# Small jobs, splits of maxima and the load of x at other steps of a batch in a fused attention and mixture-of-experts kernel

## The chip, the cores and the metric

One NeuronCore of a Trainium2 chip runs the whole program. The metric is device time in microseconds (us) of one launch.

## The reference

The input x is 16 batches of 512 rows of 128 numbers, float32. The first half is causal attention with 16 heads of 8 numbers each, an output projection, a residual and a layer norm; the second a mixture of 8 experts with two taken for each row, a residual and a layer norm:

```
q, k, v = split_heads(x @ Wq + bq), split_heads(x @ Wk + bk), split_heads(x @ Wv + bv)
scores  = einsum('bhqd,bhkd->bhqk', q, k) / sqrt(8), causal, else -10000
ctx     = einsum('bhqk,bhkd->bhqd', softmax(scores), v)
x       = layernorm(x + ctx @ Wo + bo)
top 2 of softmax(x @ gate_w + gate_b), their weights divided by their sum
out_e   = (silu(x @ w1[e]) * (x @ w3[e])) @ w2[e]
x       = layernorm(x + sum over the two experts of weight * out_e)
```

## The kernel before, in words

The attention block (from line 356) works in turns, numbered by `t.c` from -1 to 17. A turn has 16 steps, one for each head. In turn c, batch c (k = 0 in the code) has the scores of its 16 heads computed with queries as rows, only to find each row's maximum. Twelve steps behind (`LAG`) the scores are computed again with keys as rows, in `t_bank`, this time with the maximum subtracted by three more rows of the stacked operand, and ScalarE takes the exponential straight to `probs`. Heads 0 to 3 of batch c come so in steps 12 to 15 of turn c, the others in steps 0 to 11 of turn c+1 (k = -1). The probabilities of four heads are multiplied with v in three pieces in the steps of a group of four that are not its first (`context`, L703, matmuls L722); the third piece takes the diagonal blocks, which GpSimd has masked (`mask`, L577, one for each two heads, at odd steps).

Beside this there are small jobs, each once a turn, that all pass through one PSUM bank, `m_bank`: q and k of batch c+1, v of batch c, the transposes of the maxima's halves (max0 of batch c, max1 of batch c-1), and for batch c-2 the transposes of the context (ctx0, ctx1), `turn`, the output projection `out`, `xturn` and `gate`. The list `MISC` (L77) gives each a slot: TensorE does it at the end of that step, and the engine that empties the bank does so at the front of its next step (`slot == s - 1` at L875 and L1027). Each waits for the one before it to have been taken out of `m_bank`.

Each engine has one queue and works it in order, and the order is written by hand in a `body` of each engine.

- **TensorE (PE)**: in each step the mask matmul L640 (it adds a large negative number above the diagonal), the interleaved scores of both kinds (L655, L660, L666), a piece of context, the small jobs. Three score banks and three `t_bank`s are single buffers: the next step's scores wait until VectorE or ScalarE has read the last step's.
- **VectorE (DVE)**: in each step L910 (diagonal bank), L914 (the bank of long runs), in odd steps L919 (the third). After heads 7 and 15 `split_maxima` (L925) reduces all to row maxima (L939) and cuts each into three bf16 parts (L942 to L949). Its small jobs: ctx0 and ctx1 (L976, L978), `out` (L984) with the statistics (L987, L989), v (L966), gate (L992). `moments` (L1003) stands at step 11.
- **ScalarE (ACT)**: exponentials L803, L806 and in odd steps L810; copies of q, k (L820), of the maxima's rows (L832, then it issues two DMAs, L836), `turn`, `xturn` (L842, L845), the kept context (L858) and four operations of the layer norm (`normalise`, L847). q and k are split into three bf16 parts: part 0 by ACT (L826, at step 3 behind k's copy), the rest by GpSimd (L496, step 4), part 1 by ACT (L880, step 6), part 2 by GpSimd (L500, step 7).
- **GpSimd (POOL)**: masks (L583), x plus the output bias (L597, step 1), those two subtractions, the layer norm's rstd (L607 to L613, step 11), and from turn 13, step 10 on the scatter of the first 11 batches' rows by expert (L242, 88 indirect DMAs, one to two or two to one a step).
- **SyncE's queue (SP)**: the load of x of the next batch (L517), six writes of the parts to DRAM (L537), two times 12 copies from there to the stacks from which the next batch's scores are computed (L546; the first 12 are needed by step 0 of the next turn, the others by step 8), the store of the normed rows (L553), the load of x as rows for the residual (L555).

In turn 13 the routing of the first 11 batches is worked out on VectorE (`ROUTING_SLOTS`). After turn 17 the block ends for all engines, and the experts' block follows (from line 1106): 142 blocks of 128 rows, then the two outputs of each row are gathered and summed. The change leaves it alone.

Of the kernel before, what the change touches and what calls it, by code (L numbers as in the profile page):

```python
# [12 lines left out]
ACT = mybir.ActivationFunctionType  # L13
# [47 lines left out]
ROUTING_SLOTS = {0: (0,), 1: (1, 2), 2: (3, 4), 3: (5, 6), 4: (7, 8), 6: (10,), 8: (12,), 9: (13,), 10: (14,)}  # L61
SCATTER_SLOT = 10
# [293 lines left out]
def attention(nc, ctx, a, x1, logits, arena, both_probs, routing, B):  # L356
# [148 lines left out]
    with nc.Block() as block:  # L505

        @block.sync
        def _(sp):
            def body(t):
# [18 lines left out]
                if t.has(1):  # L528
# [11 lines left out]
                    for half in range(2):  # L540
# [21 lines left out]
        def _(pool):  # L562
# [23 lines left out]
            def body(t):  # L586
                for s in range(H):
# [5 lines left out]
                    if s == 1 and t.has(-2):  # L593
# [200 lines left out]
        def _(act):  # L794
# [16 lines left out]

            def misc(t, name, k):
                count = t.misc_count(name)
                b = t.batch(k)
                if name in ("q", "k"):
                    which = int(name == "k")
                    act.wait_ge(m_ready, count)
                    if which == 0 and (t.steady or t.c + k > 0):
                        act.wait_ge(part3_made, b)
                    act.activation(qk[:, which, :], m_bank[:], ACT.Identity, bias=qk_bias[:, which:which + 1]).then_inc(m_taken, 1)  # L820
                    if name == "k":
                        act.wait_ge(m_taken, count)
                        if t.steady or t.c + k > 0:

                            act.wait_ge(parts_written[t.parity(k - 1)], 16 * 2 * PARTS * (t.half(k - 1) + 1))
                        act.activation(part[0][:], qk[:], ACT.Copy).then_inc(part1_made, 1)  # L826
# [33 lines left out]
            def body(t):  # L860
                for s in range(H):
# [8 lines left out]
                    if s == 0 and t.has(-2):  # L870
                        keep_context(t, -2, NG - 1)
                    if s == HALF and t.has(-1):
                        keep_context(t, -1, s // GROUP - 1)

                    for slot, name, k in MISC:  # L875
                        if slot == s - 1 and t.has(k):
                            misc(t, name, k)
                    if s == 6 and t.has(1):
                        act.wait_ge(rest_made, t.batch(1) + 1)
                        act.activation(part[1][:], rest[:], ACT.Copy).then_inc(part2_made, 1)  # L880
                    if s == 13 and t.has(-2):
                        normalise(t)
# [8 lines left out]
        def _(dve):  # L891
# [9 lines left out]
            def maxima(t, h):  # L901
                b = t.batch(0)
                half, hh = h // HALF, h % HALF
                if not t.steady and (t.c, h) == (0, 0):
                    dve.wait_ge(low_made, 1)
# [6 lines left out]

                dve.wait_ge(s_ready[1], H * b + h + 1)
# [8 lines left out]
                if hh == HALF - 1:  # L922
                    split_maxima(t, half)

            def split_maxima(t, half):  # L925

                b = t.batch(0)
# [3 lines left out]
                if t.steady or t.c > 0:  # L931

                    dve.wait_ge(m_ready, t.before().misc_count("max0") if half == 0 else t.misc_count("max1"))
# [4 lines left out]
                step = 4 * (2 * b + half)  # L938
# [3 lines left out]
                nc.vector.tensor_scalar(pieces[0], m_by_side, -1.0, None, ALU.mult).then_inc(max_step, 1)  # L942
                dve.wait_ge(max_step, step + 2)
# [7 lines left out]
            def misc(t, name, k):  # L951
# [29 lines left out]
                elif name == "out":  # L981
# [4 lines left out]
                    dve.wait_ge(m_taken, count)  # L986
                    nc.vector.bn_stats(stats[:, 0, :], res[:, 0, :]).then_inc(stats_made, 1)  # L987
                    for n in range(1, NT):
                        nc.vector.bn_stats(stats[:, n, :], res[:, n, :]).then_inc(stats_made, 1)  # L989
                elif name == "gate":  # L990
# [5 lines left out]
            def moments(t):  # L996
# [3 lines left out]
                for n in range(NT):  # L1000
                    dve.wait_ge(stats_made, NT * b + n + 1)
                    dve.nop(nofuse=True)
                    nc.vector.bn_aggr(mean_var[:, n, :], stats[:, n, :]).then_inc(mean_made, 1)  # L1003

            def body(t):
                for s in range(H):
# [20 lines left out]
                    for slot, name, k in MISC:  # L1027
                        if slot == s - 1 and t.has(k):
                            misc(t, name, k)
                    if s == 11 and t.has(-2):  # L1030
                        moments(t)
                    for n in LOWER_STEPS.get((t.c - B, s), ()):
                        routing.lower(dve, arena, both_probs, n)
                    if t.has(0):
                        maxima(t, s)
# [442 lines left out]
```

## Time and profile before

| | us |
|---|---|
| median of 3 runs | 1252.11 |
| lowest and highest | 1246.85, 1254.35 |
| the profiled execution, own time | 1253.66 |
| its span, first to last instruction | 1251.9 |
| PE busy in the span | 1008.2 |
| DVE busy | 778.2 |
| ACT busy | 701.8 |
| POOL busy | 517.4 |
| mean granted TensorE clock | 0.928 of 2.4 GHz |

The profile gives for each engine the time in which it worked at anything, and for a stretch of the span how much of it. PE's matmuls are pipelined, so neighbouring records overlap, and some records are missing. Where an engine sat idle, the profile names what it then waited for.

### The profile page before, as it was taken

How to read it: one execution, taken by the hardware profiler on the slowest of the kernel's cores; microseconds unless marked ns; L12 is line 12 of the kernel's file. 1: busy time of each engine (PE TensorE's matmuls, PEld its weight loads, DVE VectorE, ACT ScalarE, POOL GpSimd, SP SyncE). 2: the span in 40 equal slices, each digit the busy share in tenths (PEclk: the TensorE clock that was granted, in tenths of full speed). 3: DMA queues.
4: the chain of work that ended last, by engine and by line, in shares of the span. 5: the costliest groups of instructions: out<-in, count | busy, mean ns of one | idle time of the engine just before them, and what ended most of it. 6: DMA issues, size and time to landing. Idle time of an engine off the chain costs nothing. (4 is left out here: it accounts for less than half of the span.)

```text
span 1251.9 us, 31963 instructions
## 1 busy us (share of the span) xinstructions
PE 1008.2 (81%) x10838; PEld 715.9 (57%) x10961; DVE 778.2 (62%) x1816; ACT 701.8 (56%) x1452; POOL 517.4 (41%) x532
## 2 busy tenths in 40 slices
PE   2888888888888888867788839999999997889700
PEld 0445555555554555534455528999999996778600
DVE  5677888878888888898765237333333335665334
ACT  1167777777777777745656525555555554445400
POOL 1133344443344443426888642720000017775075
PEclk9999999999999999988978559999999999999955
DMA  3822233223332223312315221321111113432122
GB/s 109 338 81 75 87 103 92 67 78 87 95 104 69 74 78 95 103 51 80 101 66 192 73 82 56 96 63 46 47 47 46 48 56 91 108 108 82 51 64 67
DMA packets 100281, 108.21 MB, mean 86 GB/s; under 512 B 16976, under 2 KB 79440, under 8 KB 100176
## 3 DMA queue, kind: packets, MB, share of 16 engines
q1 hardware_dynamic: 91024, 89.20, 23.7%
q0 software_dynamic: 8192, 16.79, 4.5%
q8 instruction: 69, 1.13, 0.4%
q10 hardware_dynamic: 960, 0.79, 0.2%
q14 instruction: 36, 0.29, 0.1%
HBM read 57.96 MB, written 43.78 MB: 81 GB/s over the span
## 5 line engine op out<-in xcount | busy, mean ns | idle before, releaser
L583 POOL TENSOR_SCALAR_AFFINE_SELECT probs<-probs 128x1024 f32<-128x1024 f32 x128 | 140.2, 1095 | 289.2 <-ACT probs L803 288.8
L803 ACT ACTIVATE probs<-t_bank 128x512 f32<-128x512 f32 x256 | 153.1, 598 | 178.3 <-PE t_bank L660 149.1
L1258 POOL DMA_INDIRECT picks<-y_slots,slot x128 | 123.6, 966 | 280.7 <-DMA y_slots<-y_out 204.6
L910 DVE TENSOR_REDUCE partial_max<-s_bank 128x4 f32<-128x512 f32 x256 | 176.0, 688 | 95.2 <-PE s_bank L666 93.1
L660 PE MATMUL t_bank<-arena 51*128 51x128 bf16 (+2 forms) x1792 | 215.9, 251 | 4.5 <-ACT probs L803 2.1
L722 PE MATMUL c_bank<-probs,v_aug 128*32 128x128 f32 (+2 forms) x3584 | 190.2, 339 | 0.0
L914 DVE TENSOR_REDUCE partial_max<-s_bank 128x4 f32<-128x512 f32 x256 | 174.0, 680 | 0.0
L1403 PEld LDWEIGHTS y_bank<-arena,h_t 128*128 128x128 f32 x1136 | 149.9, 193 | 18.5 <-issue 7.2
L1403 PE MATMUL y_bank<-arena,h_t 128*128 x1136 | 152.6, 278 | 2.9 <-ACT h_t L1358 1.5
L666 PE MATMUL s_bank<-arena 48*128 48x128 bf16 x1024 | 106.4, 227 | 59.2 <-DVE partial_max L910 40.1
L806 ACT ACTIVATE probs<-t_bank 128x512 f32<-128x512 f32 x256 | 152.7, 596 | 0.0
L242 POOL DMA_INDIRECT x_slots<-x,slot x128 | 125.7, 982 | 63.2 <-issue 33.4
L655 PE MATMUL s_bank<-arena 48*128 48x384 bf16 (+2 forms) x768 | 141.8, 286 | 6.1 <-DVE partial_max L919 6.1
L1290 DVE TENSOR_TENSOR gated<-silu,h_bank 128x512 f32<-128x512 f32 x142 | 97.4, 686 | 60.3 <-PE h_bank L1390 58.0
L1284 DVE TENSOR_TENSOR x_in_t_lower<-xt_bank,x_in_t_upper 128x128 fp32r<-128x128 f32 x142 | 41.2, 290 | 143.5 <-ACT x_in_t_upper L1363 143.3
L660 PEld LDWEIGHTS t_bank<-arena 51*128 51x128 bf16 x1792 | 115.4, 98 | 23.2 <-issue 5.7
L1353 ACT ACTIVATE y_out<-y_bank 128x128 f32<-128x128 f32 x142 | 39.4, 278 | 156.7 <-PE y_bank L1403 155.7
L1390 PE MATMUL h_bank<-probs,x_in_t_upper 128*128 x284 | 125.7, 443 | 0.0
L722 PEld LDWEIGHTS c_bank<-probs,v_aug 128*32 128x32 f32 x3584 | 93.0, 113 | 43.0 <-issue 27.1
L1390 PE MATMUL h_bank<-probs,x_in_t_lower 128*128 x284 | 113.8, 401 | 0.0
L1390 PE MATMUL h_bank<-arena,x_in_t_upper 128*128 x284 | 112.1, 395 | 0.0
L666 PEld LDWEIGHTS s_bank<-arena 48*128 48x128 bf16 x1024 | 59.9, 97 | 81.1 <-issue 65.7
(156 smaller groups left out, 1707.5 us busy)
## 6 DMA issues: line engine op xcount, KB each, us to landing
parts<-part SPq DMA_DIRECT2D x96, 128.0 KB, 2.4
arena<-parts SPq DMA_DIRECT2D x128, 96.0 KB
x_in<-x_slots SPq DMA_DIRECT2D x142, 64.0 KB
y_slots<-y_out SPq DMA_DIRECT2D x142, 64.0 KB
arena<-parts SPq DMA_DIRECT2D x128, 64.0 KB
x_slots<-probs SPq DMA_DIRECT2D x16, 512.0 KB, 5.5
x_t<-in_x_t SPq DMA_DIRECT2D x16, 256.0 KB, 3.0
arena<-parts SPq DMA_DIRECT2D x128, 32.0 KB
```

The lines of the kernel that those rows point to most:

```text
L242: pool.indirect_dma_start(out=self.x_slots[c], out_offset=bass.IndirectOffsetOnAxis(ap=self.slot[k][:, tile:tile + 1], axis=0), in_=self.x ...
L583: pool.affine_select(out=blocks, in_=blocks, compare_op=ALU.is_ge, fill=0.0, base=0, pattern=[[0, PAIR * NT], [1, P]], channel_multiplier= ...
L655: return pe.matmul(bank[:, at:at + blocks * P], q[:, n * P:(n + 1) * P], k[:, first * P:(first + blocks) * P], start=True, stop=True)
L660: return pe.matmul(bank[:, at:at + blocks * P], k_t[:, n * P:(n + 1) * P], q_t[:, first * P:(first + blocks) * P], start=True, stop=True)
L666: mm = pe.matmul(s_bank[0][:, n * P:(n + 1) * P], q[:, i * P:(i + 1) * P], k[:, i * P:(i + 1) * P], start=False, stop=(n == NT - 1), skip_ ...
L722: mm = pe.matmul(c_bank[STRIP * j:STRIP * (j + 1), first * P:(first + count) * P], v_aug[t.parity(-1)][:, NP * n + g // 2, g % 2, j, :], s ...
L803: act.activation(diagonal, t_bank[0][:], ACT.Exp, scale=SCALE).then_inc(t_taken[0], 1)
L806: act.activation(long, t_bank[1][:], ACT.Exp, scale=SCALE).then_inc(t_taken[1], 1)
L910: nc.vector.tensor_reduce(partial_max[:, half, at, DIAG_CELL::CELLS], s_bank[0][:].rearrange("p (n c) -> p n c", n=NT), AX.X, ALU.max).the ...
L914: nc.vector.tensor_reduce(partial_max[:, half, at, LOW_CELL:LOW_CELL + NT], s_bank[1][:].rearrange("p (n c) -> p n c", n=NT), AX.X, ALU.ma ...
L1390: mm = pe.matmul(bank[:], x[of_x][:], w[of_w][:, bass.ds(e, FF)], start=(n == 0), stop=(n == len(pairs) - 1))
L1403: mm = pe.matmul(y_bank[:, 0:D], h_t[t.parity(-3)][:, f, :], w2[:, bass.ds(before + f * D, D)], start=(f == 0), stop=(f == FC - 1))
```

## The change

The small jobs get new slots, and what VectorE and ScalarE do for them no longer follows from the slot, but stands in two tables, `DVE_PLACES` (ahead of a step's maxima, between the first and the second, or behind them; the second is used by no entry) and `ACT_PLACES` (ahead of a step's exponentials). The split of maxima falls into a cut (L939 and L942 of the kernel before) and a rest (L944 to L949). Statistics and moments stand together ahead of step 11's maxima. part 0 and part 1 go to ACT's steps 6 and 9. On POOL four jobs change step. The load of x for batch c+2 is issued in turn c behind the stack copies. The routing's stages and the scatter come up to two steps later.

```diff
-ROUTING_SLOTS = {0: (0,), 1: (1, 2), 2: (3, 4), 3: (5, 6), 4: (7, 8), 6: (10,), 8: (12,), 9: (13,), 10: (14,)}
-SCATTER_SLOT = 10
+ROUTING_SLOTS = {0: (0,), 1: (1, 2), 2: (3, 4), 3: (5, 6), 4: (7, 8), 7: (10,), 10: (12,), 11: (13,), 12: (14,)}
+SCATTER_SLOT = 12
 MISC = [
-    (0, "q", 1), (1, "max1", -1), (2, "k", 1), (3, "ctx0", -2), (4, "ctx1", -2), (5, "tiles", None),
-    (6, "turn", -2), (7, "ranks", None), (8, "out", -2), (9, "max0", 0), (11, "v", 0), (13, "xturn", -2),
-    (14, "gate", -2),
+    (0, "q", 1), (1, "max1", -1), (2, "k", 1), (4, "ctx0", -2), (5, "ctx1", -2), (6, "tiles", None),
+    (7, "turn", -2), (8, "out", -2), (9, "ranks", None), (9, "max0", 0), (12, "v", 0), (13, "xturn", -2),
+    (15, "gate", -2),
 ]
+BEFORE, BETWEEN, BEHIND = range(3)
+DVE_PLACES = {
+    (0, BEHIND): (("rest1", -1),),
+    (5, BEFORE): (("ctx0", -2),),
+    (6, BEHIND): (("ctx1", -2),),
+    (7, BEFORE): (("tiles", None),),
+    (8, BEFORE): (("cut0", 0), ("rest0", 0),),
+    (8, BEHIND): (("out", -2),),
+    (10, BEFORE): (("ranks", None),),
+    (11, BEFORE): (("stats", -2), ("moments", -2),),
+    (12, BEHIND): (("v", 0),),
+    (15, BEHIND): (("cut1", 0), ("gate", -2),),
+}
+ACT_PLACES = {
+    0: (("keep1", -2),),
+    1: (("q", 1),),
+    2: (("max1", -1),),
+    3: (("k", 1),),
+    6: (("part0", 1),),
+    8: (("turn", -2),),
+    9: (("keep0", -1), ("part1", 1),),
+    10: (("max0", 0),),
+    13: (("norm", -2),),
+    15: (("xturn", -2),),
+}
+XPLUS_STEP, REST_STEP, PART2_STEP, RSTD_STEP = 3, 4, 6, 8
...
-                if t.has(1):
-                    if t.has(-1):
-                        sp.wait_ge(m_ready, t.before().misc_count("v"))
-                    sp.dma_start(x_t[t.parity(1)][:], a["x_t"][t.batch(1)]).then_inc(x_t_loaded[t.parity(1)], 16)
+                if not t.steady and t.c == -1:
+                    load_x_t(t, 1)
...
+                if t.has(2):
+                    if t.has(0):
+                        sp.wait_ge(m_ready, t.misc_count("v"))
+                    load_x_t(t, 2)
                 if t.has(-2):
                     sp.wait_ge(normed, NT * (t.batch(-2) + 1))
...
-                    if s == 1 and t.has(-2):
+                    if s == XPLUS_STEP and t.has(-2):
...
-                    if s == 4 and t.has(1) and t.has(0):
+                    if s == REST_STEP and t.has(1) and t.has(0):
                         find_rest(pool, t)
-                    if s == 7 and t.has(1) and t.has(0):
+                    if s == PART2_STEP and t.has(1) and t.has(0):
                         find_last_part(pool, t)
-                    if s == 11 and t.has(-2):
+                    if s == RSTD_STEP and t.has(-2):
...
+            def maxima(t, h):
...
+                if t.has(0):
+                    diagonal_maxima(t, h)
+                beside(t, h, BETWEEN)
+                if t.has(0):
+                    lower_maxima(t, h)
+                beside(t, h, BEHIND)
...
-                if hh == HALF - 1:
-                    split_maxima(t, half)
...
+            def split_maxima(t, k, half, cut):
...
+                if not cut:
+                    split_rest(m_by_side, rest_by_side, pieces, step)
+                    return
...
+            def beside(t, s, place):
+                for name, k in DVE_PLACES.get((s, place), ()):
+                    if t.has(k):
+                        misc(t, name, k)
```

## Rows read from the trace of the kernel before

**Rows 1.** Stretches of the span: length, each engine's busy time, clock, DMA share, GB/s
```profile
27.40:109.20 81.80, 66.64 (x658) 34.07 (x666) 56.83 (x105) 37.14 (x66) 20.55 (x15) 0.98 0.55 191
109.20:531.50 422.30, 366.57 (x5588) 218.11 (x5676) 346.80 (x728) 312.42 (x594) 172.82 (x165) 1.00 0.29 85
531.50:590.30 58.80, 40.69 (x510) 22.58 (x518) 52.93 (x123) 29.71 (x56) 24.03 (x24) 0.83 0.22 66
590.30:636.20 45.90, 35.88 (x504) 21.68 (x514) 31.10 (x68) 27.22 (x53) 39.42 (x40) 0.90 0.33 100
636.20:746.10 109.90, 78.43 (x871) 47.99 (x875) 50.67 (x110) 57.04 (x111) 78.08 (x84) 0.70 0.32 104
746.10:1251.90 505.80, 413.87 (x2700) 369.26 (x2700) 224.86 (x673) 233.48 (x570) 179.36 (x187) 0.92 0.24 67
```

The busy columns are PE, PE's weight loads (PEld), DVE, ACT, POOL, in this order, each with its count of instructions.

**Rows 2.** The same view, one turn cut at DVE's starts of L910, and its sum
```profile
301.15:302.64 1.49, 0.43 (x10) 0.43 (x13) 1.28 (x3) 0.35 (x1) 0.00 (x0) 1.00 0.00 0
...
319.51:322.21 2.70, 1.87 (x29) 1.02 (x28) 2.67 (x9) 1.20 (x4) 0.45 (x1) 1.00 0.17 46
322.21:323.99 1.78, 1.11 (x16) 0.43 (x13) 1.78 (x4) 0.84 (x2) 0.64 (x1) 1.00 0.61 152
323.99:325.89 1.90, 1.50 (x29) 0.99 (x32) 1.56 (x8) 1.08 (x2) 0.20 (x1) 1.00 0.43 121
...
329.10:330.59 1.49, 0.91 (x15) 0.43 (x13) 1.28 (x3) 1.49 (x4) 0.00 (x0) 1.00 0.22 58
...
335.83:339.54 3.71, 3.34 (x55) 1.71 (x51) 3.44 (x8) 3.46 (x7) 2.33 (x2) 1.00 0.04 11
sum 38.39, PE 33.34 PEld 19.82 DVE 31.52 ACT 28.42 POOL 15.70; mean PE 2.08 PEld 1.24 DVE 1.97 ACT 1.78 POOL 0.98
```

**Rows 3.** Groups of instructions of PE in that turn: busy, mean ns, idle before
```profile
L640 PE MATMUL s_bank<-above,ident 128*128 128x512 bf16 x8 | 3.1, 387 | 1.2 <-DVE partial_max L910 1.2
```

**Rows 4.** Timeline of PE around step 8: start, us, what, count
```profile
317.60 0.39 PE L640 MATMUL s_bank<-above,ident 128*128 128x512 bf16 x1
...
318.58 1.16 PE L765 MATMUL m_bank<-wo,turned 128*128 128x128 f32 x8
```

**Rows 5.** Timeline of DVE behind steps 7, 8 and 15
```profile
318.38 0.32 DVE L939 TENSOR_REDUCE row_max<-partial_max 128x32 f32<-128x160 f32 x1
...
320.70 0.68 DVE L984 TENSOR_TENSOR res<-m_bank,res 128x512 f32<-128x512 f32 x1
...
338.21 0.75 DVE L942 TENSOR_SCALAR max_part<-row_max 128x32 bf16<-128x32 f32 x1
```

**Rows 6.** Groups of instructions of DVE in the eleven turns 109.2 to 531.5
```profile
L942 DVE TENSOR_SCALAR max_part<-row_max 128x32 bf16<-128x32 f32 x22 | 10.3, 466 | 0.8
```

**Rows 7.** Timeline of ACT behind max0
```profile
322.48 0.57 ACT L832 ACTIVATE max_rows<-m_bank 24x512 bf16<-24x512 bf16 x1
323.08 1.52 ACTq L836 DMA_DIRECT2D arena<-max_rows  x2
```

**Rows 8.** Timeline of POOL: a subtraction and x plus the bias
```profile
310.70 2.13 POOL L496 TENSOR_TENSOR rest<-qk,part 128x1024 f32<-128x1024 f32 x1
...
337.65 1.27 POOL L597 TENSOR_TENSOR res<-res,o_bias 128x512 f32<-128x512 f32 x1
```

**Rows 9.** Timeline of SP's queue: writes of the parts, stack copies
```profile
309.05 8.89 SPq L537 DMA_DIRECT2D parts<-part  x6
320.77 11.31 SPq L546 DMA_DIRECT2D arena<-parts  x24
```

**Rows 10.** A stretch of 1 us behind the first 12 stack copies
```profile
329.00:330.00 1.00, 0.42 (x7) 0.13 (x3) 1.00 (x3) 0.94 (x2) 0.00 (x0) 1.00 0.18 53
```

**Rows 11.** Waits, 27 to 112 us: us in total, times, longest
```profile
PE m_bank L741 <- DMA x_t<-in_x_t: 5.4, 2, 3.9
```

**Rows 12.** Timeline of POOL in the last turn
```profile
717.42 1.34 POOL L597 TENSOR_TENSOR res<-res,o_bias 128x512 f32<-128x512 f32 x1 [1.82 <-DMA res<-in_x_rows]
...
737.65 0.96 POOL L242 DMA_INDIRECT x_slots<-x,slot  x1 [0.30 <-issue]
```

More of the change, by code:

```diff
@@ L810, in exps, with first_of_qk @@
                     act.activation(short, t_bank[2][:], ACT.Exp, scale=SCALE).then_inc(t_taken[2], 1)
+            def first_of_qk(name):
+                return name == [other for _, other, _ in MISC if other in ("q", "k")][0]
             def misc(t, name, k):
@@ L817, in misc @@
                     act.wait_ge(m_ready, count)
-                    if which == 0 and (t.steady or t.c + k > 0):
+                    if first_of_qk(name) and (t.steady or t.c + k > 0):
                         act.wait_ge(part3_made, b)
                     act.activation(qk[:, which, :], m_bank[:], ACT.Identity, bias=qk_bias[:, which:which + 1]).then_inc(m_taken, 1)
[L821 to L826, printed above, removed]
+                elif name == "part0":
+                    act.wait_ge(m_taken, max(t.misc_count("q"), t.misc_count("k")))
+                    if t.steady or t.c + k > 0:
+                        act.wait_ge(parts_written[t.parity(k - 1)], 16 * 2 * PARTS * (t.half(k - 1) + 1))
+                    act.activation(part[0][:], qk[:], ACT.Copy).then_inc(part1_made, 1)
+                elif name == "part1":
+                    act.wait_ge(rest_made, b + 1)
+                    act.activation(part[1][:], rest[:], ACT.Copy).then_inc(part2_made, 1)
+                elif name in ("keep0", "keep1"):
+                    keep_context(t, k, 2 * int(name[-1]) + 1)
+                elif name == "norm":
+                    normalise(t)
                 elif name in ("max0", "max1"):
@@ L869, in body @@
                         routing.upper(act, arena, both_probs, n)
[L870 to L876, printed above, removed]
-                            misc(t, name, k)
[L878 to L882, printed above, removed]
+                    for name, k in ACT_PLACES.get(s, ()):
+                        if t.has(k):
+                            misc(t, name, k)
                     kk = 0 if s >= LAG else -1
@@ L921, in maxima @@
                                             ALU.max).then_inc(s_taken[2], 1)
[L922 to L927 removed]
+            def split_maxima(t, k, half, cut):
+                b = t.batch(k)
                 m = row_max[:, half, :, :]
@@ L930, in split_maxima @@
                 pieces = [max_part[:, half, :, :, n, :].rearrange("p n r i -> p (n r) i") for n in range(PARTS)]
-                if t.steady or t.c > 0:
-                    dve.wait_ge(m_ready, t.before().misc_count("max0") if half == 0 else t.misc_count("max1"))
+                step = 4 * (2 * b + half)
+                if not cut:
+                    split_rest(m_by_side, rest_by_side, pieces, step)
+                    return
+                if t.steady or t.c + k > 0:
+                    made = Turn(t.j, t.c + k, t.B, t.steady)
+                    dve.wait_ge(m_ready, made.before().misc_count("max0") if half == 0 else made.misc_count("max1"))
                 dve.wait_ge(s_taken[0], H * b + (half + 1) * HALF)
@@ L942, in split_maxima, with split_rest @@
                 nc.vector.tensor_scalar(pieces[0], m_by_side, -1.0, None, ALU.mult).then_inc(max_step, 1)
+            def split_rest(m_by_side, rest_by_side, pieces, step):
                 dve.wait_ge(max_step, step + 2)
@@ L985, in misc @@
                                             res[:].rearrange("p n d -> p (n d)"), ALU.add).then_inc(m_taken, 1)
-                    dve.wait_ge(m_taken, count)
-                    nc.vector.bn_stats(stats[:, 0, :], res[:, 0, :]).then_inc(stats_made, 1)
-                    for n in range(1, NT):
+                elif name == "stats":
+                    dve.wait_ge(m_taken, t.misc_count("out"))
+                    for n in range(NT):
                         nc.vector.bn_stats(stats[:, n, :], res[:, n, :]).then_inc(stats_made, 1)
+                elif name == "moments":
+                    moments(t)
+                elif name[:3] == "cut" or name[:4] == "rest":
+                    split_maxima(t, k, int(name[-1]), name[:3] == "cut")
                 elif name == "gate":
@@ L1026, in body @@
                         nc.vector.tensor_tensor(o_bias[:], t_bank[0][:, 0:D], o_bias[:], ALU.add).then_inc(bias_folded, 1)
[L1027 to L1031, printed above, removed]
+                    beside(t, s, BEFORE)
                     for n in LOWER_STEPS.get((t.c - B, s), ()):
                         routing.lower(dve, arena, both_probs, n)
-                    if t.has(0):
-                        maxima(t, s)
+                    maxima(t, s)
                     if t.has(None):
```

13 lines of the change are left out of this document (10 added, 3 removed).

## The prediction, made before the changed kernel was run

> **What bounds the kernel now.** I read the long stretches first [rows 1]. A first stretch of 81.8 us holds turns 0 and 1, eleven turns take 422.3 us (38.39 us each, alike to 0.02 us), turn 13 (routing) 58.8, turn 14 45.9, the rest of attention up to the experts' first load 109.9, the experts 505.8. The change touches attention only, so the eleven alike turns carry the answer. In them no engine is full: of 38.39 us PE is busy 33.3, DVE 31.5, ACT 28.4, POOL 15.7. The three score banks and three `t_bank`s are single, so PE cannot run a step ahead of DVE or ACT: a turn costs the sum over its steps of whichever side is longer there.
>
> So next I cut one turn (301.15 to 339.54) at DVE's starts of L910, one stretch a step [rows 2]. PE's idle time in a stretch is its length less its busy time: 1.06 us in step 0, 0.83 in 8, 0.67 in 9, 0.40 in 10, 0.58 in 12, 0.37 in 15; over all 16 it is 5.05. About 1.2 of it is not real: 8 of the 16 mask matmuls L640 have no record [rows 3], and each leaves a hole of about 0.15. The six steps above hold 3.91 us, nearly all that is real, and DVE is near full in most of them. The timeline of DVE says with what [rows 5]: after step 7 a split of maxima (318.38 to 319.51, 1.13 us), straight after step 8 `res` and the statistics (320.70 to 322.21, 1.5 us), after step 15 the second split, 1.7 us, since its L942 takes 0.75 and not 0.18 us.
>
> **The change part by part, for one alike turn.** PE's work is the same in sum, about 34.4 us: scores 0.98 a step (mask start to the next group, 317.60 to 318.58 [rows 4]), context pieces about 0.8, 0.8 and 1.0 (four of each), and the small jobs, of which v, out, q, k and gate are 1.0 to 1.1 each and the transposes 0.3 to 0.6.
> (a) The split after step 15 becomes a cut (two operations, 0.7 us) there and a rest (three, 0.6 us) behind step 0's maxima, and gate moves from slot 14 to 15, so PE has 1.99 + 1.0 in step 15 and 0.98 + 1.05 in step 0 against DVE's 2.6 and 1.8. PE is the longer side in both: the idle 1.06 + 0.37 = 1.43 goes. The first matrix of maxima (slot 1) is needed 2 us after the rest is done, so its move costs nothing.
> (b) Statistics and moments (0.95 + 0.36) leave steps 9 and 11 for the front of step 11. DVE has 1.8 + 1.3 (split 0, with its 0.13 wait) in step 7, 1.2 + 0.6 in 8, 1.8 in 9: 6.7 us; PE's steps 7 to 9 are 2.57 + 2.07 + 2.08 = 6.7. The idle 0.83 + 0.67 + 0.40 = 1.90 goes there. ACT is late next: behind max0 it runs L832, issues two DMAs (1.52 us) and only then the exponential PE needs [rows 7]: 0.1 + 0.60 + 1.56 + 0.60 + 0.06 = 2.9 us from the end of PE's transposes, where PE has 0.98 + 0.79 + 0.32 = 2.1. So 0.8 to 1.1 us comes back before step 11; I take 1.0. The statistics' 1.3 us lie in that hole.
> (c) v moves from slot 11 (PE 3.08 in step 11, then 0.98 in step 12 with DVE behind by v's copies) to slot 12, copied behind step 12's maxima: 0.58 goes. ctx0, ctx1, turn move a step; their DVE parts (0.73 us) meet steps where PE has 1.6 to 2.6, and nothing is due sooner than a step later. I leave 0.4 for small waits on `t_bank` releases.
> Sum: 1.43 + 1.90 + 0.58 - 1.0 - 0.4 = 2.5 us a turn, a turn of 35.9. Bounds: 1.5 (ACT's hole 1.5 us and one more of 0.5) and 3.2 (the DMA issue wholly covered); eleven turns give 27.5 (16 to 35).
> (d) On POOL x_plus moves from step 1 to 3. At 337.65 it ran under the slow L942, which ended 0.04 us after it [rows 5, 8]; over the alike turns L942 has a mean of 466 ns in 22 [rows 6], which is that pair again and again, the other split 0.18. I count that 0.57 us inside (a). The Trainium skill (SBUF — State Buffer, Who interferes with whom) says that a `tensor_scalar` able to use DVE's two-port mode and a GpSimd operation exclude each other whole, and the trace agrees. If instead 0.75 were the second half's own price, step 15's DVE side would be 3.3 us against PE's 3.0 and the sum 0.3 a turn, 3 us in all, smaller.
> (e) part0 (L826) goes from ACT's step 3 to 6, part1 (L880) from 6 to 9, so POOL waits at its steps 4 and 6 with masks queued behind, and SP's writes and stack copies come later. By my step sums (11.0 us to step 5's maxima, then its exponentials and the copy, 1.06) part0 is made 13.2 us into the turn, L496 (2.13 us [rows 8]) ends 15.3; part1, behind step 8's exponentials (from 18.1), the context copy (0.6) and its own 1.06, 20.1; L500 22.2; the mask queued behind it 23.4, wanted by PE's step 11 at 25.1. SP then has two writes, 1.2; their landing, 2.8 (from the sixth write's end to the first copy [rows 9]); 12 of the 24 copies, 5.4 to 5.7; the last one landing 2.8 after issue, where the DMA share dips to 0.18 at 329 [rows 10]: 34.6 us. Step 0 wants them at 35.5. So the cost is nothing, with 0.9 us to spare; it was 10 us before. A skill page (DMA: Bandwidth & Descriptors, Anatomy of one DMA) gives a fixed part of about 2.0 us; by that estimate the last copy lands at 33.8, with 1.7 to spare.
> (f) x's load is the same job: in SP's queue it moves before two transfers, no more, though named a turn ahead, and PE waited for x twice only, at the start [rows 11], where its place is unchanged. Nothing. It waits for v of slot 12, long made when SP gets there; x1 and res behind it arrive by 7 us into the next turn, and x_plus at step 3 is where they are wanted.
>
> **The other turns.** Turns 0 and 1 have no context or half the small jobs: 0.4 + 1.6. Turn 13 is full on DVE (52.9 of 58.8) and keeps that work: 1 (-2 to 3). Turn 14 has 24 scatters at 1.27 us on POOL and is stretched by it; rstd at POOL's step 8 instead of 11 lets it and turn 15 end about 5 us sooner together, then POOL itself (masks behind scatters) is the bound. Against that the scatter starts two steps later: three fewer in turn 13, and two of 88 left for after the last turn. In the last turn x_plus waited for a load until 717.42 and the last scatter was issued at 737.65 [rows 12]; the experts begin 8.5 us behind it, at 746.1 [rows 1]. Now rstd waits for moments with nine scatters behind it plus two, against three: by POOL's queue 6 us later. Net -1 (-6 to 5).
> Total 0.4 + 1.6 + 27.5 + 1 - 1 = 29.5 us. The profiled execution took 1253.66 us around a span of 1251.9, 1.5 above the median 1252.11; I set it against the median: 1223 us.
>
> **The rivals.**
> R1, late stacks: (e)'s chain becomes the turn. For: only 0.9 us to spare, two unknown landings. Against: the dip. Each us beyond the spare adds 1 to a turn; 2 late gives 35.9 + 1.1 and a gain of 15 in the alike turns, in all 1235; 3 late 1246.
> R2, late masks: POOL stands at its step 6 for part1 and the mask for step 11 is queued behind. 1.7 us to spare; if it is 1 late, 11 us back, 1234.
> R3, slower: R1's chain with the stack copies slowed by the second half's copies now issued right behind them. It decides from 34.6 + 3.8: then a turn is 38.8 and all is lost; 6 us late gives 41.0, 1252 + 2.6 x 11 = 1281. Against: the first 12 copies stood ahead of the other 12 before as well, which started at once (24 in 11.31 us [rows 9]).
> R4, the change does not do what it says: max0 and max1 keep slots 9 and 1 and ACT's steps 10 and 2, so no row of maxima comes sooner; and if the idle only wanders to ACT, 1248.
>
> Chances: forecast with turns of 35.2 to 36.5 (1211 to 1230) 0.70; R1 0.14; R2 0.07; R3 0.04; R4 0.05. About 1% (12.5 us) is what a measurement here tells from no change. Faster by over 1%: the forecast, most of R1 (0.09) and all of R2: 0.86. Within: 0.10. Slower 0.04. Range 1211 to 1240.
>
> **What would show it.** Alike turns of 35.9 us with PE busy as before; L942 0.18 us in both halves; a wait of PE of about 1 us for ACT's L803 behind max0, no wait on stack copies at step 0; L826 ending near 13 us into a turn; turn 14 shorter, turn 15 longer; the last scatter further behind the last rstd. It is wrong if PE waits at step 0 for DMA, or in step 11 for POOL, or if step 10's hole exceeds 1.5 us.

## The result, and the profile after

The changed kernel takes **1280.64 us** (median of 4 runs, 1273.55 to 1282.18) against 1249.48 for the kernel before (median of 4, 1245.86 to 1254.35): a ratio of 1.023, 95% interval 1.018 to 1.028. It is slower by 31 us; the prediction said 1223, with 1211 to 1240 as its range and 0.04 on slower. The profiled execution took 1273.55 us, its span is 1271.6 against 1251.9, so 19.7 us of the loss stand in the traces compared here.

From the page of the changed kernel, how long each engine was busy:

```profile
PE 1010.7 (79%) x10838; PEld 715.5 (56%) x10961; DVE 772.2 (61%) x1816; ACT 703.0 (55%) x1452; POOL 517.4 (41%) x532
```

The engines have as much to do as before. What the kernel lost is waiting. The long stretches of the changed kernel answer to [rows 1] one by one (turns 0 and 1, the eleven alike turns, turn 13, turn 14, the rest of attention, the experts):

```profile
27.50:106.30 78.80, 64.04 (x656) 33.08 (x664) 55.47 (x102) 35.98 (x64) 19.30 (x14) 1.00 0.54 190
106.30:543.90 437.60, 375.07 (x5587) 222.01 (x5676) 338.64 (x727) 313.23 (x594) 172.13 (x165) 0.95 0.28 81
543.90:610.30 66.40, 42.07 (x516) 22.31 (x520) 55.83 (x122) 29.70 (x56) 23.37 (x23) 0.82 0.24 72
610.30:649.20 38.90, 33.07 (x510) 19.86 (x514) 31.15 (x67) 28.61 (x54) 32.49 (x33) 0.99 0.36 109
649.20:765.40 116.20, 75.95 (x872) 46.33 (x875) 51.18 (x113) 57.12 (x111) 87.60 (x93) 0.71 0.31 103
765.40:1271.60 506.20, 414.25 (x2700) 369.68 (x2700) 224.87 (x673) 233.54 (x570) 179.36 (x187) 0.91 0.24 67
```

Against before: 3.0 less, 15.3 more, 7.6 more, 7.0 less, 6.3 more, 0.4 more, in sum 19.6. The alike turns went from 38.39 to 39.78 us, and their clock from 1.00 to 0.95.

Two steps and the sum of the alike turn that begins at 258.67, cut at DVE's starts of L950 (L910 before), same columns:

```profile
258.67:264.70 6.03, 2.69 (x19) 0.95 (x15) 1.76 (x6) 1.77 (x3) 0.00 (x0) 0.85 0.50 166
...
295.76:298.72 2.96, 2.80 (x60) 2.30 (x57) 2.48 (x6) 2.06 (x4) 1.09 (x1) 1.00 0.50 151
sum 40.05, PE 34.15 PEld 20.08 DVE 30.78 ACT 28.57 POOL 15.65; mean PE 2.13 PEld 1.26 DVE 1.92 ACT 1.79 POOL 0.98
```

Step 0 is 6.03 us long where it was 1.49 [rows 2], with PE busy for 2.69 of it and all other engines for under 1.8. Step 15 is shorter as meant, 2.96 against 3.71. The waits of the eleven alike turns, by what was waited for (us in total, times, longest), name the cause in one row:

```profile
PE m_bank L774 <- DMA x_t<-in_x_t: 33.7, 11, 4.3
```

PE waits for the load of x before q, at step 0, once in every turn; before, it did so only twice behind its first load, near the start [rows 11]. SP's queue shows where that load stands (start, us, what, count), over one turn at full clock and one later:

```profile
198.51 10.25 SPq L566 DMA_DIRECT2D parts<-part  x6
210.67 9.64 SPq L575 DMA_DIRECT2D arena<-parts  x24
220.36 0.36 SPq L538 DMA_DIRECT2D x_t<-in_x_t  x1
...
276.38 10.27 SPq L566 DMA_DIRECT2D parts<-part  x6
288.52 11.32 SPq L575 DMA_DIRECT2D arena<-parts  x24
299.88 0.36 SPq L538 DMA_DIRECT2D x_t<-in_x_t  x1
```

And PE's timeline at q of four turns, with the wait in brackets:

```profile
185.79 1.10 PE L774 MATMUL m_bank<-x_t,wq 128*128 128x512 f32 x2 [1.93 <-DMA x_t<-in_x_t]
223.29 1.10 PE L774 MATMUL m_bank<-x_t,wq 128*128 128x512 f32 x2 [2.21 <-DMA x_t<-in_x_t]
262.24 1.46 PE L774 MATMUL m_bank<-x_t,wq 128*128 128x512 f32 x2 [3.34 <-DMA x_t<-in_x_t]
302.77 2.04 PE L774 MATMUL m_bank<-x_t,wq 128*128 128x512 f32 x2 [3.83 <-DMA x_t<-in_x_t]
```

In the alike turns q starts 2.9 to 3.4 us after the load was issued (220.36 to 223.29, 299.88 to 302.77). The load is issued when the 24th stack copy has been, and those copies come later than before because part 0 and part 1 are made three steps later. Between, on ACT and POOL:

```profile
275.29 1.07 ACT L861 ACTIVATE part<-qk 128x1024 bf16<-128x1024 f32 x1
276.44 2.14 POOL L524 TENSOR_TENSOR rest<-qk,part 128x1024 f32<-128x1024 f32 x1 [4.09 <-ACT part L861]
281.94 1.07 ACT L864 ACTIVATE part<-rest 128x1024 bf16<-128x1024 f32 x1
283.09 2.14 POOL L528 TENSOR_TENSOR part<-rest,part 128x1024 bf16<-128x1024 f32 x1 [3.46 <-ACT part L864]
```

This is a **closed loop**, and its length is the turn: from q (262.24) to part 0 (275.29) 13.05 us, part 0 to the end of the sixth write (286.65) 11.36, to the first copy 1.87, 24 copies and the load's issue 11.36, the load's landing 2.89: 40.53 us from one q to the next. The same sum from 185.79 to 223.29, a turn at full clock, is 37.50: its copies take 9.64 us, and q to part 0 is 11.63 (part 0 there starts at 197.42).

Whether the turn ends up above or below the old one depends on two more parts of the loop, the clock and the pace of the copies. Turns 3 to 5, at full clock and with 24 copies in 9.4 to 9.6 us, take 37.2 to 37.9 us, still less than the 38.39 before, so there the wait only takes back most of what the other moves gain. In turns 6 to 12 a stretch at half clock, 1.2 GHz instead of 2.4, comes with each wait, the copies take up to 11.3 us, and the turns 39.8 to 41.5. Such a stretch of turn 6 and one of turn 10:

```profile
262.80:266.20 3.40, 3.40 (x25) 1.10 (x24) 1.50 (x3) 2.16 (x4) 0.74 (x1) 0.51 0.06 22
...
423.30:430.10 6.80, 6.31 (x38) 2.51 (x40) 2.08 (x4) 2.85 (x5) 2.32 (x2) 0.50 0.22 60
```

### The profile page after: what moved, and what is told of

It is laid out like the page before. It is cut to its first block and busy times, and to the rows that moved or that the text cites. A ratio compares the mean times of both kernels' runs of the same rounds, so it can differ in the third digit from the quotient of the medians.

```text
span 1271.6 us, 31964 instructions
## 1 busy us (share of the span) xinstructions
PE 1010.7 (79%) x10838; PEld 715.5 (56%) x10961; DVE 772.2 (61%) x1816; ACT 703.0 (55%) x1452; POOL 517.4 (41%) x532
## 5 line engine op out<-in xcount | busy, mean ns | idle before, releaser
L950 DVE TENSOR_REDUCE partial_max<-s_bank 128x4 f32<-128x512 f32 x256 | 176.6, 690 | 137.6 <-PE s_bank L699 136.6
L693 PE MATMUL t_bank<-arena 51*128 51x128 bf16 (+2 forms) x1792 | 210.9, 254 | 0.4 <-ACT probs L836 0.2
```

The source lines that it names most:

```text
L693: return pe.matmul(bank[:, at:at + blocks * P], k_t[:, n * P:(n + 1) * P], q_t[:, first * P:(first + blocks) * P], start=True, stop=True)
L950: nc.vector.tensor_reduce(partial_max[:, half, at, DIAG_CELL::CELLS], s_bank[0][:].rearrange("p (n c) -> p n c", n=NT), AX.X, ALU.max).the ...
```

## The experiments

The theory, A: the load of x behind late stack copies makes the loop above, and without it the new steps give about what was forecast. Against it B: something else in the new order costs the time at step 0 (the split's rest there, or the copies' own delay), and C: the tables themselves gain little, so the forecast's terms were wrong too. Step and turn lengths below are differences of DVE's starts of the diagonal maxima, means over the eleven alike turns (39.78 us in the changed kernel).

**e1, the load alone moved.** The changed kernel, with x's load issued between the two halves of the stack copies.

```diff
+            def load_next_x(t):
+                if t.has(0):
+                    sp.wait_ge(m_ready, t.misc_count("v"))
+                load_x_t(t, 2)
...
                     for half in range(2):
+                        if half == 1 and t.has(2):
+                            load_next_x(t)
...
-                if t.has(2):
-                    if t.has(0):
-                        sp.wait_ge(m_ready, t.misc_count("v"))
-                    load_x_t(t, 2)
+                if t.has(2) and not t.has(1):
+                    load_next_x(t)
```

> The changed kernel with one edit: x of batch c+2 is loaded between the two halves of the stack copies (12 copies, x, 12 copies), not behind all 24. Theory A (x's load, issued behind the late stack copies, is all that went wrong: PE's q at slot 0 waits for it, and the half clock in the steps behind that wait is its follow-up): the load lands about 6 us sooner, q waits for nothing, the alike turns take 35.9 us, no half clock in them, and the whole about 1221 us (1250 less 3 in turns 0 and 1, 27 in the eleven, plus 2 in turn 13). Theory B (the stack copies themselves are late, or the order of the jobs holds another wait as long): the wait moves to the stack copies or stays, turns of 39 us or more, over 1260.

Measured: 1217.31 us (1216.77 to 1217.6), ratio 0.974 (0.969 to 0.979). So one DMA's place in a queue is worth 5% of the kernel. SP's queue in one of its turns, then two of its stretches (the alike turns with the last 8 us of turn 1, and turn 13) and the sum of one alike turn:

```profile
292.24 10.30 SPq L571 DMA_DIRECT2D parts<-part  x6
305.16 4.70 SPq L582 DMA_DIRECT2D arena<-parts  x12
309.90 0.36 SPq L538 DMA_DIRECT2D x_t<-in_x_t  x1
310.30 6.25 SPq L582 DMA_DIRECT2D arena<-parts  x12
```

```profile
95.00:490.90 395.90, 366.31 (x5715) 221.08 (x5800) 345.72 (x740) 317.44 (x605) 174.35 (x167) 1.00 0.33 93
490.90:554.40 63.50, 40.96 (x516) 22.28 (x518) 56.12 (x122) 29.32 (x56) 23.29 (x22) 0.81 0.25 74
...
sum 35.27, PE 32.65 PEld 19.70 DVE 30.78 ACT 28.33 POOL 15.65; mean PE 2.04 PEld 1.23 DVE 1.92 ACT 1.77 POOL 0.98
```

The load is issued at 309.90 and q starts at 314.77, 4.9 us later, where 2.9 suffice. The clock is 1.00 through, no wait of PE for x or for the stack copies is left in the alike turns, and a turn is 35.25 us, where 35.9 was expected: 4.5 less than in the changed kernel, in steps 0 and 1 (5.87 to 1.85, 2.59 to 1.95). The last copies, now later by the load's 0.4 us, hold nothing up. That is A. B falls, and so does C, since the turn is 3.1 us shorter than before the change.

**e2, the cause of the lateness removed instead.** The changed kernel with part 0 and part 1 at ACT's steps 3 and 6 and POOL's last subtraction at step 7 again; x's load stays behind all copies.

```diff
-    3: (("k", 1),),
-    6: (("part0", 1),),
+    3: (("k", 1), ("part0", 1)),
+    6: (("part1", 1),),
...
-    9: (("keep0", -1), ("part1", 1),),
+    9: (("keep0", -1),),
...
-XPLUS_STEP, REST_STEP, PART2_STEP, RSTD_STEP = 3, 4, 6, 8
+XPLUS_STEP, REST_STEP, PART2_STEP, RSTD_STEP = 3, 4, 7, 8
```

> The changed kernel with parts 0 and 1 of q and k made at ACT's steps 3 and 6 and the last part by POOL at step 7, as before the change; x stays behind all 24 copies. Theory A, with its second half (the copies are late because part 0 and part 1 were moved three steps): all of SP's queue comes 7 us sooner, q waits for nothing, turns of 36 to 36.7 us (ACT's copies now stand in steps with k and before exponentials that PE wants, up to 0.7 us), 1221 to 1230 us. Rival (x's place in the queue alone is wrong, not the parts' delay): q still waits 2 us or more, over 1250.

Measured: 1229.66 us (1226.16 to 1231.55), ratio 0.985 (0.980 to 0.989), turns of 35.87. The other remedy works as well: step 0 is 1.85 us. It is 0.62 us a turn behind e1: 0.82 at steps 3 to 5 (2.70, 2.11, 2.05 against 2.24, 1.93, 1.87), of which step 10 gives 0.20 back (2.63 against 2.84). So the late parts are a gain of 0.62 a turn by themselves; the prediction had counted none. ACT's step 3, which no longer holds two jobs, is the likely reason.

**e3, the late parts in the kernel before.** Its x load stands behind the copies too, and behind the store and the load of rows.

```diff
-                        act.activation(part[0][:], qk[:], ACT.Copy).then_inc(part1_made, 1)
...
+                    if s == 6 and t.has(1):
+                        act.wait_ge(m_taken, t.misc_count("k"))
...
+                        act.activation(part[0][:], qk[:], ACT.Copy).then_inc(part1_made, 1)
-                    if s == 6 and t.has(1):
+                    if s == 9 and t.has(1):
```

> The kernel before with part 0 made at ACT's step 6 and part 1 at step 9, nothing else. Theory A: the same loop (q, part 0, part 1, stack copies, x's load, q) closes here too and is longer than in the changed kernel, since x stands behind x1 and res as well (1.2 us) and steps 6 to 8 are 1.3 us longer: alike turns of about 43.7 us, 1300 to 1312 us. Rival (the new order of the small jobs is what hurts): within 1% of 1250.

Measured: 1284.96 us (1282.04 to 1287.06), ratio 1.028 (1.022 to 1.033), turns of 41.1 us. From its waits in the alike turns and SP's queue:

```profile
PE m_bank L741 <- DMA x_t<-in_x_t: 28.8, 11, 4.0
```

```profile
300.50 10.25 SPq L546 DMA_DIRECT2D arena<-parts  x24
310.79 0.51 SPq L553 DMA_DIRECT2D x<-ctx_n  x1
311.35 0.59 SPq L555 DMA_DIRECT2D res<-in_x_rows  x1
311.99 0.47 SPq L517 DMA_DIRECT2D x_t<-in_x_t  x1
```

The late parts alone turn the kernel before into one as slow as the changed one, by the same wait. The direction was expected, the size was not: 2.7 us a turn more, where 5.3 were expected (43.7, and 1300 us or more in all).

**e4, the load's new place in the kernel before.** Two transfers sooner and named a turn ahead, all else as it was.

```diff
-                if t.has(1):
-                    if t.has(-1):
-                        sp.wait_ge(m_ready, t.before().misc_count("v"))
-                    sp.dma_start(x_t[t.parity(1)][:], a["x_t"][t.batch(1)]).then_inc(x_t_loaded[t.parity(1)], 16)
+                if t.c == -1:
+                    load_x_t(t, 1)
...
+                if t.has(2):
+                    if t.has(0):
+                        sp.wait_ge(m_ready, t.misc_count("v"))
+                    load_x_t(t, 2)
                 if t.has(-2):
                     sp.wait_ge(normed, NT * (t.batch(-2) + 1))
```

> The kernel before with x's load where the changed kernel has it, behind the stack copies and before the store of x1 and the load of res. Both theories: the load was issued 6 us before PE's q wants it and has landed; no change, 1250 us, turns of 38.39. If the place by itself cost (its wait for v of the same turn holds SP), over 1260.

Measured: 1252.02 us, ratio 1.000 (0.997 to 1.002), turns of 38.40. Nothing, as the prediction's (f) said of the load's own edit. So the late parts are what costs, and they cost only through the load that stands behind them in SP's queue, at its old place (e3) as at its new one. The new place does no harm: the next run shows that the old one would be worse.

**e12, the load two transfers later in the changed kernel**, behind the store and the load of rows, as it stood before. It tests the closed loop by its length.

```diff
-                if t.has(2):
-                    if t.has(0):
-                        sp.wait_ge(m_ready, t.misc_count("v"))
-                    load_x_t(t, 2)
                 if t.has(-2):
...
                     sp.dma_start(res[:], a["x_rows"][t.batch(-1)]).then_inc(x_rows_loaded, 16)
+                if t.has(2):
+                    if t.has(0):
+                        sp.wait_ge(m_ready, t.misc_count("v"))
+                    load_x_t(t, 2)
```

> The changed kernel with x's load behind the store of x1 and the load of res, 1.2 us further back in SP's queue. Theory A says that the wait is part of a closed loop (q, part 0, part 1, copies, x's load, q of the next turn), so that each us in SP's queue ahead of x adds one to every turn: alike turns 1.2 us longer (about 40.9 on the mean of turns 3 to 12), 13 us in all, 1290 to 1297 us, and the share of half clock goes up. Rival (q waits for a load that is late by a fixed time, whatever is ahead of it): no change, 1281.

Measured: 1300.56 us (1295.55 to 1303.42), ratio 1.039 (1.036 to 1.043), turns of 41.6 against 39.8. The queue in front of the load is 1.2 us longer (0.51 and 0.59 and what lies between), and the turn 1.8; over turns 3 to 12, for which 40.9 was expected, it is 41.8. Its waits:

```profile
PE m_bank L774 <- DMA x_t<-in_x_t: 49.5, 11, 5.7
```

The rest can be found by cutting both loops at the same points, as means over the alike turns. From the first copy to the load's issue it is 11.5 us against 10.3, from q to part 0 13.4 against 13.1, from the load's issue to q 3.4 against 3.1, and the other two pieces agree within 0.1. The second has to do with the clock: a stretch at half clock comes with the wait in every turn here, in the changed kernel not in its turns 3 to 5. Why x lands 0.3 us later was not tried. That a delay put into the queue comes back whole in each turn is the closed loop.

**The terms of the sum, one by one, in the kernel before.** e5: x_plus on POOL at step 3 instead of 1 (`s == 3` for `s == 1`). e6: the statistics L987 and L989 from behind `out` to the front of `moments` in step 11. e7: `(12, "v", 0)` for `(11, "v", 0)`. e8: the second split's last three operations behind step 0's maxima. The core of e6 and e8:

```diff
+                dve.wait_ge(m_taken, t.misc_count("out"))
+                for n in range(NT):
+                    nc.vector.bn_stats(stats[:, n, :], res[:, n, :]).then_inc(stats_made, 1)
...
+                    if s == 0 and t.has(-1):
+                        rest_of_half1(t)
```

> The kernel before with x plus the output bias on POOL's step 3 instead of 1, nothing else. Term (d) of the prediction: L942 of the second half no longer meets L597 and takes 0.18 us; step 15 is 0.57 us shorter, the alike turns 37.8 us, the whole 6 us (0.5%) less. Rival: 0.75 us is that half's own price, L942 stays at 0.75, no change.

> The kernel before with the statistics of the layer norm made ahead of step 11's maxima, straight before moments, instead of behind out. Term (b) read alone: steps 8 to 10 lose 1.9 us and ACT's hole behind max0 gives back 1.0, so 0.9 us a turn and 10 us in all. Rival: v is still at slot 11, DVE starts step 11 late by the statistics and PE's 3.08 us of step 11 come behind it, so all comes back in steps 10 and 11: turns of 38.4, no change. By the step sums the rival is likelier (steps 8 to 11 now 9.66 us, then 9.59).

> The kernel before with v at slot 12 instead of 11, nothing else. Term (c): the hole of 0.58 us in step 12 goes, steps 11 to 14 are 0.6 to 0.8 us shorter, alike turns of 37.6 to 37.8 us, the whole 7 to 9 us (0.6%) less. Rival: the hole moves to the next pair of steps, no change.

> The kernel before with the last three operations of the second half's split made behind the next turn's step 0, x plus bias still at POOL's step 1. Term (a) without the lock and without gate's move: step 15 is 0.6 us shorter and PE's idle in step 0 goes down by as much, alike turns of 37.8, 6 us less in all; L942 stays at 0.75. Rival: the rest in step 0 holds step 1 by the same 0.6 us, no change.

| | us | ratio (95%) | alike turn, against 38.39 | where |
|---|---|---|---|---|
| e5 | 1246.11 | 0.996 (0.994 to 0.998) | 37.83 | step 15: 3.71 to 3.14 |
| e6 | 1252.71 | 1.000 (0.999 to 1.002) | 38.41 | step 8: 2.70 to 1.80, step 10: 1.90 to 2.64 |
| e7 | 1240.24 | 0.990 (0.987 to 0.993) | 37.42 | step 11: 3.20 to 2.09, step 12: 1.49 to 2.09 |
| e8 | 1243.99 | 0.994 (0.992 to 0.997) | 37.73 | step 15: 3.71 to 3.05 |

The group of L942 in the alike turns of e5 (busy us, mean ns, idle before), which was 466 ns [rows 6]:

```profile
L942 DVE TENSOR_SCALAR max_part<-row_max 128x32 bf16<-128x32 f32 x22 | 4.0, 182 | 0.8
```

e5 and e8 came out as expected, e7 gained more (37.42 where 37.6 to 37.8 was expected), and e6 went its rival's way. Moving POOL's x_plus away took the whole 0.57 us, as (d) had said: in e8, which leaves x_plus where it was, the same line keeps a mean of 453 ns. Steps 8 and 10 of a turn of e6:

```profile
358.04:359.84 1.80, 0.96 (x21) 0.60 (x20) 1.80 (x4) 0.29 (x2) 0.00 (x0) 1.00 0.03 5
...
361.63:364.25 2.62, 1.60 (x31) 0.89 (x28) 2.35 (x11) 1.08 (x2) 0.19 (x1) 1.00 0.53 136
```

What step 8 gives, step 10 takes: ACT is busy 1.08 of 2.62 us, since it issues two DMAs behind max0's rows (1.5 us, as in [rows 7]) before the next exponential, and while it does, PE has nothing to run.

**e9, e10, e11: turn 13 and turn 14, on top of e1.** e9 puts `ranks` at slot 7, the later routing stages at steps 8, 9, 10 and the first scatter at slot 10; e10 spreads the scatters otherwise; e11 does both.

```diff
-ROUTING_SLOTS = {0: (0,), 1: (1, 2), 2: (3, 4), 3: (5, 6), 4: (7, 8), 7: (10,), 10: (12,), 11: (13,), 12: (14,)}
-SCATTER_SLOT = 12
+ROUTING_SLOTS = {0: (0,), 1: (1, 2), 2: (3, 4), 3: (5, 6), 4: (7, 8), 7: (10,), 8: (12,), 9: (13,), 10: (14,)}
+SCATTER_SLOT = 10
...
-SCATTERS = ((2, 1), (2, 1), (2, 1), (1, 1), (1, 1))
+SCATTERS = ((2, 1), (1, 1), (2, 1), (2, 1), (1, 1))
```

> Run e1 (x between the halves, 1217 us) with the routing's ranks at slot 7 behind turn, read by DVE ahead of step 8's maxima, the later routing stages and the scatter's start two steps sooner, as before the change. Turn 13 took 63.5 us in e1 against 58.8 before the change. Theory C (the routing's places cost it: DVE waited 2.4 us around ranks, which holds max0 back, and stands full in step 12): turn 13 about 60 us, and three scatters sooner (3.8 us of POOL's queue in the end), 1210 to 1214 us. Rival (all of it is DVE's port held by POOL's subtractions and masks, which now lie under the splits: 3 us more of DVE busy time): turn 13 stays at 62 or more, 1213 to 1218 by the scatter's gain alone.

> Run e1 with 16 scatters instead of 24 in turn 14 and 24 instead of 16 in turn 16 (86 in the turns as before). Theory D (POOL's scatters stretch turn 14, 39.5 us against 35.3, and in turn 16 POOL has some 9 us of waits to put them in): turn 14 about 35.5, the experts' first load 4 to 8 us sooner, 1209 to 1213 us. Rival (POOL's queue is full from turn 13 to the block's end, so what is not done in turn 14 comes back): 1217.

> Both edits of e9 and e10 on e1. If both gains are there and add: 1203 to 1209 us; if POOL's queue decides either way, no less than the better of the two.

Measured: e9 1216.74 us, ratio 0.972 (0.969 to 0.975); e10 1219.55, 0.975 (0.971 to 0.978); e11 1212.45 (1211.35 to 1212.81), 0.968 (0.965 to 0.971). Turns 13 and 14 and the rest of attention, first of e9, then of e11 (e1: 63.5, 39.5, 115.8):

```profile
490.00:551.10 61.10, 43.32 (x524) 23.27 (x520) 54.16 (x121) 29.31 (x55) 21.06 (x21) 0.80 0.24 71
551.10:595.80 44.70, 37.27 (x518) 21.23 (x516) 33.56 (x66) 28.88 (x54) 38.32 (x39) 0.93 0.36 110
595.80:708.90 113.10, 79.46 (x879) 47.75 (x875) 49.79 (x113) 57.23 (x111) 83.83 (x89) 0.70 0.31 103
```

```profile
491.10:551.20 60.10, 43.77 (x523) 23.21 (x518) 53.29 (x122) 29.29 (x56) 21.45 (x21) 0.80 0.27 77
551.20:588.00 36.80, 34.43 (x522) 19.69 (x516) 32.76 (x67) 28.91 (x55) 32.26 (x32) 1.00 0.33 98
588.00:703.70 115.70, 80.00 (x873) 47.90 (x873) 49.33 (x114) 56.98 (x111) 89.24 (x95) 0.68 0.33 109
```

All three gained less than expected (1210 to 1214, 1209 to 1213, 1203 to 1209 us). e9 takes 2.4 us out of turn 13, and turn 14 gives 5.2 back; more scatters before its masks on POOL (38.32 us busy against 33.07 in e1) are the likely reason. e10 takes 2.7 out of turn 14 (36.8), and turn 13 (64.5, 1.0 more) and the rest of attention (119.2, 3.4 more) give it back, as its rival said. Only the two together keep both: the experts begin at 703.7 us, against 709.7 in e1. e11 is the fastest kernel of the study; that it beats e1 rests on intervals that just overlap (0.965 to 0.971, 0.969 to 0.979), on its four runs (1211.35 to 1212.81 us against 1216.77 to 1217.6) and on the 6 us between the traces.

## Why the prediction failed

**(f), the load of x: wrong, and it decides the case.** The prediction costed the load by its own move, "before two transfers, no more", and by PE having waited for x twice only. The first half was right, as e4 shows. What was left out is that (e) moves everything in SP's queue that stands behind part 2, and the load is in that queue behind all 24 copies. In the kernel before it was issued at 333.33 us, and q began at 338.05, ahead of the turn's end at 339.54 [rows 2]:

```profile
333.33 0.46 SPq L517 DMA_DIRECT2D x_t<-in_x_t  x1
...
338.05 1.12 PE L741 MATMUL m_bank<-x_t,wq 128*128 128x512 f32 x2
```

With 2.9 for the landing, 1.8 us were to spare before q, and behind q PE was idle for another 1.4. The first copy stands 19.6 us into the turn there [rows 2, 9] and 25.8 us into it in e1 (305.16, turn start 279.34): 6.2 us later, in a turn that is 3.1 us shorter. That is more than the spare, whatever the load's own place. The words "a turn ahead" name the batch. The instruction is issued at the end of the turn that precedes its use, as it was before.

**(e), the late parts: its own chain right, followed to the wrong end.** The first 12 copies did come in time for step 0, as the prediction reckoned; no wait for them stands in the traces. It stopped at the 12th copy. Carried on with its own numbers, the 12th copy is issued at 34.6 - 2.8 = 31.8 us into the turn, 12 more take 5.7, and the load, issued at 37.5, lands 2.9 later, at 40.4. q, where x is in time, starts 0.15 us into its turn (e1), so q to q is 40.2 us. The alike turns measured 39.8. That these are so near is partly luck: the prediction had 2.8 us from the sixth write to the first copy, where most turns have 1.8 to 1.9, and no half clock, without which three loops took 37.2, 37.5 and 39.0 us. The prediction's estimate of 33.8 goes by the 2.0 us that the Trainium skill (DMA: Bandwidth & Descriptors, Anatomy of one DMA) gives for a DMA that GpSimd issues; the copies are issued by SP, and no wait here shows when they land. R3 had the stack copies as the mechanism, a turn of 41.0 and 1281 us in all. That this total was the one measured is luck, since PE doesn't wait for the copies; its chance of 0.04 was for another thing. Of the signs given for a failure, "PE waits at step 0 for DMA" is the one that came.

**The alike turn without the load: right in sum, not in its terms.** e1 has 35.25 us where 35.9 was forecast. Against before its steps 0 to 2 are 0.34 longer (the rest of the split has moved there), 3 to 6 1.01 shorter, 7 to 10 equal, 11 to 14 1.71 shorter, 15 0.75 shorter. Term by term:
- (a) and (d): 1.43 was forecast for steps 15 and 0. Step 15 gave 0.75, steps 0 to 2 took 0.34 back, and gate's leaving gave step 14 0.89 (2.66 in e7, 1.77 in e1). Together 1.30. L942 at 0.18 us is confirmed by e5. The Trainium skill (SBUF — State Buffer, Who interferes with whom) has the two-port `tensor_scalar` and a GpSimd operation exclude each other whole, and e5's 182 ns where 466 stood agrees.
- (b): 1.90 less ACT's 1.0 was forecast, 0.9 net. e6 gave 0.0: 0.91 less in step 8, 0.74 more in step 10 and 0.16 more in step 11. The statistics stood in step 8 alone. In step 9 DVE is busy for all of its 1.78 us with the step's own three maxima [rows 2], and e6 left that length as it was; the 0.67 of PE's idle time there could not be won by this move.
- (c): 0.58 was forecast for v's move, 0.97 measured by e7. The step that v leaves loses 1.11, the one it enters gains 0.60, and the two behind it lose 0.32 and 0.15.
- (e): what e1 has over e2 was not forecast at all: 0.82 in steps 3 to 5, most of the 1.01 in steps 3 to 6, and 0.62 net.
So (b) and (c) were mis-sized and an uncounted gain made up for it; that the sum is within 0.7 us of the forecast is partly luck.

**Turns 0 and 1:** 2.0 was forecast; 3.0 in the changed kernel, 6.3 in e1 (75.5 against 81.8).

**Turn 13: wrong.** A gain of 1 (-2 to 3) was forecast. It is 7.6 longer, and 4.7 in e1, where x is in time. The rows of e1 for the cut and the rest of its two splits, which had 382 and 192 ns before:

```profile
L992 DVE TENSOR_SCALAR max_part<-row_max 128x32 bf16<-128x32 f32 x2 | 2.1, 1051 | 0.1
...
L997 DVE SCALAR_TENSOR_TENSOR max_rest<-row_max,max_part 128x32 f32<-128x32 f32 x2 | 1.2, 598 | 0.0
```

and in the changed kernel, DVE then POOL at the same time:

```profile
579.36 1.92 DVE L987 TENSOR_SCALAR max_part<-row_max 128x32 bf16<-128x32 f32 x1
581.32 1.02 DVE L992 SCALAR_TENSOR_TENSOR max_rest<-row_max,max_part 128x32 f32<-128x32 f32 x1
```

```profile
579.13 2.12 POOL L528 TENSOR_TENSOR part<-rest,part 128x1024 bf16<-128x1024 f32 x1 [7.96 <-ACT part L864]
581.20 1.09 POOL L616 TENSOR_SCALAR_AFFINE_SELECT probs<-probs 128x1024 f32<-128x1024 f32 x1
```

With POOL's jobs elsewhere, the first split of this turn meets the last subtraction and then a mask: L987 ends 0.03 us after L528, L992 just after the mask, 1.74 and 0.84 us over their 0.18. The same section of the Trainium skill has a DVE operation with two inputs in SBUF contend with a GpSimd operation that reads it; L992 (row_max and max_part) under the mask agrees, by 1.02 against 0.18 us. The prediction moved x_plus away from one split and did not look at what would stand under the other. Against the turn before, where the other split had met x_plus, the group's rows come to 2.15 us more (1.34 for the cut, 0.81 for the rest), in e1 and in the changed kernel alike. e9 leaves them as they are (1081 and 598 ns) and takes 2.4 off by the ranks and the routing's order: together 4.5 of e1's 4.7. That the 2.15 pass whole into the length of the turn was not tried by itself.

**Turn 14 and the tail: within the range.** From turn 14's start to the experts' first load it was 155.8 us, with 1 more forecast (-5 to 6): 155.1 in the changed kernel, 155.3 in e1. Turn 14 fell from 45.9 to 38.9 and the rest took nearly all of it, behind nine scatters that now follow the last rstd (the prediction had eleven, against three before); POOL's timeline shows the first and the last:

```profile
744.90 1.04 POOL L643 TENSOR_TENSOR rstd<-var_eps,minus_half 128x4 f32<-128x4 f32 x1
...
746.76 1.03 POOL L270 DMA_INDIRECT x_slots<-x,slot  x1 [0.48 <-issue]
...
756.96 0.96 POOL L270 DMA_INDIRECT x_slots<-x,slot  x1 [0.30 <-issue]
```

## What to carry to other kernels

When a step is moved in one engine's order, follow everything that stands behind it in each queue to each reader, into the next turn, not only the transfer that the move is about. Ask of a load "a turn ahead" when it is issued and when its reader comes, and put it in front of a batch of small transfers that nobody waits for yet. An end of a turn that feeds the start of the next closes a loop, and then a microsecond anywhere on it costs one in every turn, though no engine is full.

## What the runs showed of the hardware

- In turns 3 to 5 of the changed kernel, with waits of PE for x of 1.9 to 2.6 us, the clock stayed at 2.4 GHz. With the waits of 3.2 us in turn 2 and 3.3 in turn 6 came a stretch of 1.2 GHz (granted 0.5) of 3.4 us, and in each of turns 7 to 12 one of 6.8 us. Five of these six waits were 3.2 to 4.3 us long; that of turn 10 was 1.87, and the clock fell at 423.3, while PE stood idle from 421.9 to 423.8. So the length of the wait alone does not tell. From q to part 0 it took 11.6 us at full clock and 13.1 to 14.2 in turns 6 to 12, which lies on the loop; PE's busy time in turn 6 is 34.15 us, against 32.65 in e1.
- The same 24 stack copies took 9.3 us to issue in one turn and 11.3 in another of the same kernel. What sets their pace was not tried.
- The experts' first load came at 765.43 us, 7.5 us behind the end of the last scatter (757.92), and 7.5 us behind it in the kernel before as well (738.61 to 746.11). POOL's closing drain ends at 765.19, 7.3 us behind that scatter.
